# A separate patch-weight load and later waits on the constants in a two-layer fusion kernel

### Which function is being tuned?

```python
def tok(images):                                   # 49 patches of 768 values per image
    x = patches @ W_patch + b_patch + pos_embed
    coords, spinor = x @ W_coord + b_coord, x @ W_spinor + b_spinor
    K0 = sum(spinor * spinor, axis=-1)
    x_enh = (coords @ W_embed + b_embed) * K0[..., None] + x
    return (layernorm(x_enh) * ln_gamma + ln_beta) @ W_out + b_out
h = concatenate([tok(x), txt], axis=1)             # 126 tokens of 128
h = h + L0_attn(layernorm(h))                      # causal mask, 8 heads
h = h + L0_ffn(layernorm(h))                       # 32 experts, top 2
h = h + L1_attn(layernorm(h))
h = h + L1_ffn(layernorm(h))                       # 8 heads, top 8 of 128 x 128 keys, row gathers
```

### What does the change do?

The patch weights leave the pack `tok` for a pack of their own, `patch`, loaded on the ScalarE queue. On the SyncE queue the first patches and text now stand ahead of `tok`. TensorE no longer waits for all constants before its first piece: it waits for `patch` in `a_x`, for `tok` in `a_cs`, for the bf16 identity and mask in `a_scores_a`, and for VectorE's constants in `weighted_values`. ScalarE waits for `tok` alone at its start and copies the mask in its first `a_cT`, where it waits for `at0`. These waits are issued only in stages with a fixed pair number, outside the steady loop.

```diff
-N_CONSTS = 6
+N_CONSTS = 4
 PACKS = {
-    "tok": {"w_patch": (128, KCH * D), "pos": (128, NTOK), ...
+    "patch": {"w_patch": (128, KCH * D)},
+    "tok": {"pos": (128, NTOK), ...
         consts = signal("consts", 0)
+        mask_sb = signal("mask_sb", 0)
...
+            load(0)
             sp.dma_start(packed["tok"][:, :], packs["tok"]).then_inc(loaded["tok"].sem, 16)
-            load(0)
             sp.dma_start(packed["at0"][:, :], packs["at0"]).then_inc(loaded["at0"].sem, 16)
...
             def a_x(pair):
                 if isinstance(pair, int):
-                    pe.wait_ge(loaded["tok"].sem, 16)
+                    pe.wait_ge(loaded["patch"].sem, 16)
...
-                    last = mm(bank(4, 128, 2 * NTOK), W("tok", "w_patch")[:, c * D:(c + 1) * D],
+                    last = mm(bank(4, 128, 2 * NTOK), W("patch", "w_patch")[:, c * D:(c + 1) * D],
...
             def a_cs(pair):
+                if isinstance(pair, int):
+                    pe.wait_ge(loaded["tok"].sem, 16)
...
             def a_scores_a(pair):
+                if isinstance(pair, int):
+                    pe.wait_ge(mask_sb.sem, 2)
...
             def weighted_values(pair, n, to, part):
+                if isinstance(pair, int):
+                    pe.wait_ge(consts.sem, N_CONSTS)
...
-            pe.wait_ge(consts.sem, N_CONSTS)
             run(SCHEDULE["pe"], pieces(True), a=0)
...
             def a_cT(pair):                                             # ScalarE
+                if isinstance(pair, int) and pair == 0:
+                    act.wait_ge(loaded["at0"].sem, 16)
+                    copy(mask16[:, :], W("at0", "mask")).then_inc(mask_sb.sem, 1)
                 act.wait_ge(cT_mm.sem, cT_mm.at(pair, 1))
...
+            act.dma_start(packed["patch"][:, :], packs["patch"]).then_inc(loaded["patch"].sem, 16)
+            act.sem_inc(yT_sb.sem, 2)
             act.wait_ge(loaded["tok"].sem, 16)
-            act.wait_ge(loaded["at0"].sem, 16)
-            act.sem_inc(yT_sb.sem, 2)
-            copy(ident16[:, :], ident[0:S, 0:S]).then_inc(consts.sem, 1)
-            copy(mask16[:, :], W("at0", "mask")).then_inc(consts.sem, 1)
+            copy(ident16[:, :], ident[0:S, 0:S]).then_inc(mask_sb.sem, 1)
```

More of the change, by code:

```diff
@@ L113 @@
 PACKS = {
-    "tok": {"w_patch": (128, KCH * D), "pos": (128, NTOK), "b_patch": (128, 1), "w_cs": (128, DC + DS),
+    "patch": {"w_patch": (128, KCH * D)},
+    "tok": {"pos": (128, NTOK), "b_patch": (128, 1), "w_cs": (128, DC + DS),
             "b_cs": (NTOK, DC + DS), "w_emb": (DC + 1, D), "ident": (128, 128), "ln_g": (128, 1),
@@ L1334, in _layouts @@
     packs = {
+        "patch": {"w_patch": i["L0_tok_W_patch"].reshape(KCH, 128, D).transpose(1, 0, 2)},
         "tok": {
-            "w_patch": i["L0_tok_W_patch"].reshape(KCH, 128, D).transpose(1, 0, 2),
             "pos": i["L0_tok_pos_embed"][0].T, "b_patch": i["L0_tok_b_patch"],
```

### What did one profiled run look like?

How to read it: one execution, slowest core, us unless ns; L and a number is a source line. 1 busy time by engine, 2 the same in 40 slices (tenths; PEclk the granted TensorE clock), 3 DMA queues, 4 the chain that set the end, 5 groups by cost and what they waited for, 6 DMA issues and landing times.

```text
span 2761.4 us, 44035 instructions
## 1 busy us (share of the span) xinstructions
PE 1773.7 (64%) x10656; PEld 1491.4 (54%) x10656; DVE 1831.6 (66%) x10580; ACT 1139.0 (41%) x3507; POOL 1948.1 (71%) x2052
## 2 busy tenths in 40 slices
PE   5967485765848677574858668485866848574312
PEld 3746364654746565464746557474655637464211
DVE  2567676767767666776766677676667768673621
ACT  1315334462533436353344635344453534444222
POOL 0037777777777777777777777777777777777775
PEclk9968687776868677686867767686877768775655
DMA  2013333333333333333333333333333333333332
GB/s 117 6 55 106 107 111 105 113 105 112 105 107 110 104 113 105 112 105 107 110 104 113 105 112 105 107 110 107 111 105 112 105 106 106 106 105 106 105 106 84
DMA packets 108610, 285.51 MB, mean 103 GB/s; under 512 B 33728, under 2 KB 40224, under 8 KB 108192
## 3 DMA queue, kind: packets, MB, share of 16 engines
q0 software_dynamic: 98304, 268.57, 33.3%
q1 hardware_dynamic: 10144, 15.45, 1.6%
HBM read 281.81 MB, written 2.06 MB: 103 GB/s over the span
## 4 chain that ended last, share of the span: by engine, by line
POOL 48%; issue 20%; DVE 19%; PE 9%; DMA 2%; ACT 1%; DVEq 0%; POOLq 0%; SPq 0%; ACTq 0%
POOL s_ring L379 48%; PE ps L427 7%; DVE s_i L1102 5%; DVE s_s L1091 4%; DVE s_ring L1196 3%; DMA s_ring<-rows,s_idx 2%; DVE s_bpos L1121 1%; DVE s_h L1061 1%; ACT s_prob L784 1%; DVE s_best L1116 1%; PE ps L696 1%; DVE s_picked L1147 1%; PE ps L559 1%; DVE s_sums L1110 0%; PE ps L432 0%
## 5 line engine op out<-in xcount | busy, mean ns | idle before, releaser
L379 POOL DMA_INDIRECT s_ring<-rows,s_idx x2048 | 1947.9, 951 | 796.5 <-issue 790.4
L696 PE MATMUL ps<-s_w_tok,s_ring 126*128 126x126 f32 x2048 | 394.8, 363 | 390.6 <-ACT s_ring L865 390.4
L865 ACT ACTIVATE s_ring<-s_ring,s_val 126x128 f32<-126x128 f32 x2048 | 616.5, 396 | 51.5 <-DVE s_val L1219 51.5
L1196 DVE CUSTOM_DVE_ANT_0 s_ring<-s_ring,ps 126x128 f32<-126x128 f32 x2048 | 440.5, 282 | 278.4 <-DMA s_ring<-rows,s_idx 270.8
L696 PEld LDWEIGHTS ps<-s_w_tok,s_ring 126*128 126x128 f32 x2048 | 338.6, 194 | 431.7 <-ACT s_ring L865 421.9
L1061 DVE SCALAR_TENSOR_TENSOR s_h<-ps,s_wmoe,s_h 126x128 f32<-126x128 f32 x1024 | 287.8, 343 | 105.1 <-PE ps L427 77.3
L819 ACT ACTIVATE s_hidT<-ps 128x504 f32<-128x504 f32 x256 | 151.4, 591 | 447.9 <-PE ps L427 447.9
L427 PE MATMUL ps<-s_hnTB,s_w_moe 128*128 128x252 f32 x1024 | 299.8, 420 | 0.0
L427 PEld LDWEIGHTS ps<-s_w_moe,s_hidT 128*126 128x126 f32 x2048 | 270.4, 195 | 40.9 <-issue 24.8
L427 PE MATMUL ps<-s_w_moe,s_hidT 128*126 128x128 f32 x2048 | 279.4, 281 | 11.6 <-DVEq L1067 10.5
L427 PE MATMUL ps<-s_w_pk,s_qhT 64*126 64x128 f32 x1024 | 98.0, 354 | 182.8 <-DVE s_i L1102 182.0
(11 more groups left out here) (137 smaller groups left out, 2246.9 us busy)
## 6 DMA issues: line engine op xcount, KB each, us to landing
s_ring<-rows,s_idx POOLq DMA_INDIRECT x2048
s_patches<-patches SPq DMA_DIRECT2D x16, 294.0 KB, 3.1
s_w_moe<-pack_moe SPq DMA_DIRECT2D x1, 4128.0 KB, 15.8
out<-s_y SPq DMA_DIRECT2D x32, 63.0 KB
s_h<-txt SPq DMA_DIRECT2D x16, 77.0 KB
s_w_pk<-pack_pk SPq DMA_DIRECT2D x1, 1032.0 KB, 18.4
s_w_at<-pack_at SPq DMA_DIRECT2D x1, 777.5 KB, 6.3
s_w_tok<-pack_tok SPq DMA_DIRECT2D x1, 742.0 KB, 4.2
```

The source lines that it names most:

```text
L379: pool.indirect_dma_start(ring[:, k % SLOTS, r, :], None, rows, bass.IndirectOffsetOnAxis(ap=idx[:, k // HQ, col:col + 1], axis=0),).then_ ...
L696: last = pe.matmul(ps[0:D, 7, j * S:(j + 1) * S], ring[0:S, k % SLOTS, r, D:2 * D], ident[0:S, 0:S], start=k % HQ == 0 and r == 0, stop=k ...
L865: last = act.activation(row, row, ACT.Copy, scale=val[:, k % 2, r:r + 1])
L1196: dve.tensor_tensor_reduce(out=row, in0=row, in1=qcur[:, k // HQ, :], scale=1.0, scalar=0.0, op0=ALU.mult, op1=ALU.add, accum_out=xd[:, b, ...
```

### What were the times without the change?

| | |
|---|---|
| median of three runs | 2766.53 us |
| the profiled execution's own time | 2763.25 us |
| its span | 2761.4 us |
| GpSimd busy, 2,048 gathers on L379 | 1947.9 us, 951 ns each |
| TensorE busy | 1773.7 us |
| VectorE busy | 1831.6 us |
| ScalarE busy | 1139.0 us |
| chain that ended last | GpSimd 48%, issue 20%, VectorE 19%, TensorE 9%, DMA 2%, ScalarE 1% |
| first gather starts | 173.36 us |
| granted TensorE clock, 0 to 130 us | 1.00 |
| the same, 130 to 140, 140 to 150, 150 to 160, 160 to 172.5 us | 0.79, 0.50, 0.84, 0.64 |

### What was expected?

GpSimd's gathers were taken to bound the kernel after the start; patch matmuls starting at 4.8 or 5.6 us instead of 10.51 would gain 4.9 to 5.7 us, giving 2761.3 us, 5.2 us less, range 2758 to 2764.5 us.

### Faster or slower?

The kernel needs nearly the same time, 0.18% less.

The kernel takes 2761.97 us (median of 14 runs, 2759.25 to 2764.72) against 2766.49 us before (14 runs, 2763.05 to 2769.76): 4.5 us less, a ratio of 0.9982 with a 95% interval of 0.9974 to 0.9991. A later comparison gave 2762.20 against 2769.48 us, a ratio of 0.9977 (0.9967 to 0.9986).

What follows compares the result with a forecast made beforehand.

Steps and rivals of the forecast that it cites:

- GpSimd's gathers set the end and have no slack: After the start: GpSimd's gathers bound the kernel, 1.25 us per gather, without a break until the last one.
- a shift of the start comes back in full: Chain from patch matmuls to first gather: what is saved before them returns at the end, 4.9 to 5.7 us.
- The landing of the two transfers: Before the patch matmuls: patches and weights, 694,000 bytes, there at 4.8 us, or 5.6 us if engines are shared.
- The landing of tok: Kernel start: tok lands at about 6.3 us, and the position bias behind it is done before its reader.
- The clock: Clock at 1.00 until 130 us, falling to 0.50 in a thin stretch at 140 to 150 us.
- the allowance: For a shifted chain meeting the clock's thin stretch a little differently: 1 or 2 us either way.
- The table load: Kernel start: 1.28 us ahead of the patch matmuls before; after, behind tok at about 6.3 us, done before its reader.
- The size and the chances: Whole kernel: 5.2 us less; faster by over 0.2% 0.49, within 0.2% 0.48, slower 0.03.

Runs made afterwards that it cites:

- held once: Whole change, with GpSimd filling ten scratch rows (4.71 us) between the first index and its first gather; 2762.17 us, ratio 0.9995 against the kernel before.

### Why was the prediction right?

**The main cause.** TensorE's patch matmuls start 5.76 us earlier (4.75 against 10.51 us), because they wait for the patches and their weights alone, and no longer for the mask copy behind the at0 pack and ScalarE's table load. That start heads the chain of work to GpSimd's first row gather, and the 2,048 gathers then follow each other, 0.30 us apart, to the end. Moving the waits alone, with the weights still in the large pack, starts TensorE 4.37 us earlier and gave a ratio of 0.9980 (0.9971 to 0.9989), as much as the whole change's 0.9982 (0.9974 to 0.9991). The pack on its own queue, with TensorE's old wait kept, starts it 1.35 us earlier and gave 0.9995 (0.9986 to 1.0005), 3.95 us slower than the waits alone on the same chip. Those 1.35 us are nearly all the table load (1.28 us), which moved from 8.66 to 1.24 us, and which moves without the pack too. With the waits moved the pack adds a further 1.39 us of start (6.14 to 4.75 us); whether these reach the time is below what the runs resolve.

**That GpSimd's gathers set the end and have no slack: right.** Holding only the first gather back by about 19.4 us, with everything ahead of it as early as with the change, made the kernel 18.6 us slower than the change on the same chip. GpSimd's waits show the same in one line each: apart from the first wait its idle time is some 0.30 us a gather, before and after.

**That a shift of the start comes back in full: right on average.** 5.76 us are 0.21% of 2766 us, a ratio of 0.9979, which lies in the intervals of both comparisons (0.9982 and 0.9977). The other way round, TensorE's start put off until the last pack had landed, 11.84 us later than before, cost 11.0 us. How exact the return is at the size of the change the runs don't resolve: the two intervals leave room for 2.5 to 7.2 us and for 3.9 to 9.1 us. The long delays, 11.0 of 11.84 us and 18.6 of 19.4 us, bind it closer.

**The landing of the two transfers: right in size, in part by luck.** The patches and the weights, 694,000 bytes, were forecast to be there at 4.8 us, from the bytes moved before plus a lag of 0.6 us (by the same rows nearer 0.7 us), or at 5.6 us if the text and the rest of tok shared the engines; 4.75 us was measured. They did share them: by 4.5 us the engines had moved 856,000 bytes, 162,000 more than the two transfers. But more was moved early than before, 798,000 bytes by 4.2 us against 712,000, which would about make up for it; the weights on the second queue landed in 2.8 us.

**The landing of tok: mis-sized, without harm.** The shrunk tok pack was forecast to land at about 6.3 us; 7.2 us was measured. The position bias that needs it was ready only 0.26 us before its reader in that trace; another quarter of a microsecond would have put the shrunk pack on the path.

**The clock: the reading was wrong, the allowance about right.** The prediction took the granted clock's 1.00 up to 130 us as full speed. The rows of one shape in the kernel before say otherwise:

```profile
76.81 2.05 PE L427 MATMUL ps<-s_hnTB,s_w_moe 128*128 128x252 f32 x4
...
88.01 1.02 PE L427 MATMUL ps<-s_hnTB,s_w_moe 128*128 128x252 f32 x4
```

Four matmuls of 252 columns take 2.05 us up to about 79 us and 1.02 us later. TensorE thus begins at its lower level, 1.2 GHz, comes to 2.4 GHz at about 81 us, first falls back between 132 and 133 us, where the granted clock leaves 1.00, and switches several times more before the first gather. The allowance of 1 or 2 us either way came out as a spread of 3.8 us between the traces (161.9 to 165.7 us from TensorE's start to the first gather), also between two executions of the changed kernel, which took 164.33 and 162.88 us. The Trainium skill (TensorE: Matmul & The Clock Gate, "Part 1: The HAM clock gate") says that the gate's phase doesn't restart with the kernel, so that the switch comes at another place from run to run. The two traces of the changed kernel agree: by the durations the rate rose at about 76.4 and 75.6 us, and it first fell at about 121 and 127 us.

**The table load.** It was named as a cost behind the packs, and rightly: 1.28 us, on the path before and off it after. That it would still run behind the tok pack, out of the path, was wrong: it ran at 1.25 us, before any pack was there, and the forecast start didn't rest on this. The Trainium skill (ScalarE: Activation LUTs, "What ACT_TABLE_LOAD costs") gives 1283 ns for it, which agrees, and a drain of about 1380 ns beside it for a switch to a different set. The trace before shows nothing of a drain at this first load: it ends at 9.94 us and the next ScalarE instruction starts at 9.96. That it moved because one wait now stands directly ahead of the first activation, where two waits and a semaphore increment stood before, is argued from the code and wasn't tried apart.

**The size and the chances.** 5.2 us less was forecast; 4.5 us was measured in one comparison and 7.3 us in another. A gain of 0.2% on a kernel whose executions differ by 5 to 9 us is as close to the bound as it was said to be.

### What carries over to other kernels?

Give each wait at a kernel's start to the first instruction that needs what is waited for: one wait for all constants made the first matmuls wait until 10.51 us for a mask whose first reader, in the kernel after, starts at 40.22 us. When one engine works without idling to the end, price a change ahead of it by the shift of that engine's first instruction, and look in the trace for what is on that chain, a table load included. For a gain near 0.2% a pair of traces decides nothing; read the landmarks (start, first gather, last gather) and let repeated runs on one chip give the ratio.

### What did the hardware show that was not expected?

The granted clock read 1.00 in stretches where TensorE ran at half its rate. The same piece shows it plainest in two executions whose code is the same up to there; the timeline of TensorE in the change's first trace:

```profile
50.60 6.85 PE L429 MATMUL ps<-s_vA,s_probT 126*126 126x17 f32 x32
```

and in the kernel whose first gather was held once:

```profile
50.17 3.79 PE L433 MATMUL ps<-s_vA,s_probT 126*126 126x17 f32 x32
```

The first trace's granted clock for 40 to 60 us reads (busy us by engine, then PEclk, DMA share, GB/s)

```profile
40.00:60.00 20.00, 16.22 (x92) 13.35 (x91) 3.00 (x4) 6.91 (x22) 0.00 (x0) 1.00 0.00 1
```

and the other's

```profile
40.00:60.00 20.00, 15.51 (x105) 12.40 (x103) 5.37 (x17) 6.89 (x22) 0.00 (x0) 0.75 0.02 5
```

so the faster stretch has the lower figure. In each of the eight traces it reads 1.00 from the start until TensorE first falls back, whatever the matmuls do, and agrees with their durations after that: with the later waits alone it reads 0.50 from 50 to 74 us, where four matmuls of 252 columns take 2.04 and 2.05 us. Up to the first fall the duration of a known shape is the safer witness. And the gathers' stretch, 2,048 gathers of 1.25 us, varies by 6.8 us between traces (2569.1 to 2575.9 us), 3 ns a gather, which is more than the change's whole gain. What makes a gather 3 ns longer in one execution than in another stays open.
